# Unit 1 prepared in unit 0's loop step, and the feed-forward weights split on ScalarE and GpSimd

### What does this kernel compute?

```python
h = layernorm(x)                                   # over the 256 positions
q = rope(split_heads(Wq @ h + bq)); k = rope(split_heads(Wk @ c + bk)); v = split_heads(Wv @ c + bv)
p = softmax(q @ k.T / sqrt(16))                    # 8 heads of 16 channels, 256 x 256 scores
x = x + tanh(g_xattn) * (Wo @ (p @ v) + bo)
y = square(relu(layernorm(x) @ W_fc.T)) @ W_proj.T # 256 -> 1024 -> 256
for _ in range(5):                                 # integrate and fire
    mem = 0.9 * mem + y - (mem > 1); spikes += (mem > 1)
x = x + tanh(g_ffn) * spikes / 5
```

### What was edited?

Thirteen pieces of the first units get other slots (`FIRST` is added to the slot of a unit's piece, unit by unit). Unit 1's loads go to step -3, its normalization, its high halves and ScalarE's copies of its projections to step -2. The means of `wfc` follow unit 1's q projection on TensorE, the centring follows unit 1's rotation on VectorE. The high halves of `wproj` and `wfc` are copies on ScalarE behind `part2` of units 0 and 1; the low halves are differences on GpSimd, `wfc` in two pieces behind unit 1's last part, `wproj` in four pieces in the work of units 1 to 3. `parts` gets a second buffer. Each waiter has a semaphore of its own weight in place of the shared ones.

```diff
 EDGE = 4
 FIRST = {
+    "load_x": (0, -57, 0, 0), "load_ctx": (0, -61, 0, 0), "stats1": (0, -25, 0, 0),
+    "norm1": (0, -53, 0, 0), "xn_high": (0, -56, 0, 0), "xn_low": (0, -48, 0, 0),
+    "ctx_high": (0, -34, 0, 0), "k_out": (0, -45, 0, 0), "q_out": (0, -46, 0, 0),
+    "turned": (0, -2, 0, 0), "v_out": (5, 0, 0, 0), "part2": (0, -22, 0, 0), "rs1": (0, 0, 10, 0),
 }
...
+WPROJ_PARTS = 4
+WPROJ_PART = FF // 128 // WPROJ_PARTS
+WPROJ_BEHIND_ROPE = {1: 0, 2: 2, 3: 3}
...
-        parts = sb("parts", [128, 6, W], BF16)
+        parts = two("parts", [128, 6, W], BF16)
...
+            def wfc_rest():
+                pool.wait_ge(wfc_high, 1)
+                for n in range(2):
+                    nc.gpsimd.tensor_tensor(wfc_lo[:, n, :], wfc_sb[:, n, :],
+                                            wfc_hi[:, n, :].bitcast(F32), ALU.subtract
+                                            ).then_inc(wfc_low, 1)
+
+            def wproj_rest(part):
+                pool.wait_ge(wproj_high, 1)
+                rows = slice(WPROJ_PART * part, WPROJ_PART * (part + 1))
+                nc.gpsimd.tensor_tensor(wproj_lo[:, rows, :], wproj_sb[:, rows, :],
+                                        wproj_hi[:, rows, :].bitcast(F32), ALU.subtract
+                                        ).then_inc(wproj_low, 1)
...
                     if (u := due(i, s, 2, "rope")) and not vector_splits(u):
                         rotate_qk(pool, nc.gpsimd, u)
+                        if u.k in WPROJ_BEHIND_ROPE:
+                            wproj_rest(WPROJ_BEHIND_ROPE[u.k])
...
                         last_part(pool, nc.gpsimd, u)
+                        if u.k == 1:
+                            wfc_rest()
                     if u := due(i, s, 3, "ctx_low"):
...
+                        if u.k == 2:
+                            wproj_rest(1)
...
             def rectify(u, f):
+                if u.k == 0 and f == 0:
+                    act.wait_ge(wproj_low, WPROJ_PARTS)
...
-                        other = u.ahead(-1)
                         for b in range(NB):
-                            wait(act, stacked[other.par][b], other.pair_count(96, 96))
-                        nc.scalar.activation(parts[:, 0:6:3, :], qk[u.par][:, :, :], ACT.Copy
+                            wait(act, stacked[u.par][b], u.pair_count(96, 0))
+                        nc.scalar.activation(parts[u.par][:, 0:6:3, :], qk[u.par][:, :, :], ACT.Copy
                                              ).then_inc(p1_done, 1)
                     if u := due(i, s, 2, "part2"):
...
+                        if u.k == 0:
+                            act.wait_ge(s_wproj, 16)
+                            nc.scalar.activation(wproj_hi[:, :, :], wproj_sb, ACT.Copy).then_inc(wproj_high, 1)
+                        if u.k == 1:
+                            act.wait_ge(s_centred, 4)
+                            nc.scalar.activation(wfc_hi[:, :, :], wfc_sb, ACT.Copy).then_inc(wfc_high, 1)
...
                             if u.k == 0 and n == 0:
-                                act.wait_ge(s_split, 2)
+                                act.wait_ge(wfc_low, 2)
...
-                if i == -1:
-                    dve.wait_ge(s_mean, 1)
-                    for n in range(2):
-                        for f in range(2):
-                            cols = wfc_sb[:, n, f * 512:(f + 1) * 512]
-                            nc.vector.tensor_tensor(cols, cols, score_bank[f][:, :], ALU.subtract
-                                                    ).then_inc(s_centred, 1)
-                    dve.wait_ge(s_centred, 4)
-                    split(wfc_sb, wfc_hi, wfc_lo, 0)
-                if i == 0:
-                    split(wproj_sb, wproj_hi, wproj_lo, 1)
-
-            def split(raw, hi, lo, n):
-                dve.wait_ge(s_ffn, 32)
-                nc.vector.tensor_copy(hi[:, :, :], raw).then_inc(s_split, 1)
-                dve.wait_ge(s_split, 2 * n + 1)
-                nc.vector.tensor_tensor(lo[:, :, :], raw, hi[:, :, :].bitcast(F32),
-                                        ALU.subtract).then_inc(s_split, 1)
+
+            def centre_weights():
+                dve.wait_ge(s_mean, 1)
+                for n in range(2):
+                    for f in range(2):
+                        cols = wfc_sb[:, n, f * 512:(f + 1) * 512]
+                        nc.vector.tensor_tensor(cols, cols, score_bank[f][:, :], ALU.subtract
+                                                ).then_inc(s_centred, 1)
...
                                 ALU.mult).then_inc(turned_done, 1)
+                            if u.k == 1 and n == 1:
+                                centre_weights()
...
-                if i == -1:
-                    pe.wait_ge(s_ffn, 32)
-                    pe.wait_ge(s_const, 4)
-                    for f in range(2):
-                        for n in range(2):
-                            last = nc.tensor.matmul(score_bank[f][:, :], mean_sb[:, :],
-                                                    wfc_sb[:, n, f * 512:(f + 1) * 512],
-                                                    start=(n == 0), stop=(n == 1))
-                    last.then_inc(s_mean, 1)
+
+            def weight_means():
+                pe.wait_ge(s_wfc, 16)
...
                 project(ga, 0, xn_hi, xn_lo).then_inc(q_mm, 1)
+                if u.k == 1:
+                    weight_means()
...
                     if u.k == 0:
-                        pe.wait_ge(s_split, 4)
+                        pe.wait_ge(wfc_low, 2)
...
                             pe.wait_ge(s_gscaled, 1)
+                            pe.wait_ge(wproj_low, WPROJ_PARTS)
```

More of the change, by code:

```diff
@@ L213, in build @@
         ga, gb = bank("ga"), bank("gb")
-        s_wqk, s_w, s_small, s_ffn = sem("s_wqk"), sem("s_w"), sem("s_small"), sem("s_ffn")
-        s_const, s_split, s_gate, s_bvo, s_bias = (sem("s_const"), sem("s_split"), sem("s_gate"),
-                                                   sem("s_bvo"), sem("s_bias"))
+        s_wqk, s_w, s_small = sem("s_wqk"), sem("s_w"), sem("s_small")
+        s_wfc, wfc_high, wfc_low = sem("s_wfc"), sem("wfc_high"), sem("wfc_low")
+        s_wproj, wproj_high, wproj_low = sem("s_wproj"), sem("wproj_high"), sem("wproj_low")
+        s_const, s_gate, s_bvo, s_bias = sem("s_const"), sem("s_gate"), sem("s_bvo"), sem("s_bias")
         s_gscaled, s_half, s_ones = sem("s_gscaled"), sem("s_half"), sem("s_ones")
@@ L274, in first_rest @@
             wait(eng, p1_done, u.count(1, 1))
-            arith.tensor_tensor(qk[u.par][:, :, :], qk[u.par][:, :, :], parts[:, 0:6:3, :],
+            arith.tensor_tensor(qk[u.par][:, :, :], qk[u.par][:, :, :], parts[u.par][:, 0:6:3, :],
                                 ALU.subtract).then_inc(r1_done, 1)
@@ L279, in last_part @@
             wait(eng, p2_done, u.count(1, 1))
-            arith.tensor_tensor(parts[:, 2:6:3, :], qk[u.par][:, :, :], parts[:, 1:6:3, :],
+            arith.tensor_tensor(parts[u.par][:, 2:6:3, :], qk[u.par][:, :, :], parts[u.par][:, 1:6:3, :],
                                 ALU.subtract).then_inc(p3_done, 1)
@@ L300, in once @@
                         sp.dma_start(dst[:, :], src).then_inc(s_w, 16)
-                    sp.dma_start(wfc_sb, wfc.rearrange("(n p) f -> p n f", p=128)).then_inc(s_ffn, 16)
-                    sp.dma_start(wproj_sb, wproj.rearrange("(n p) f -> p n f", p=128)).then_inc(s_ffn, 16)
+                    sp.dma_start(wfc_sb, wfc.rearrange("(n p) f -> p n f", p=128)).then_inc(s_wfc, 16)
+                    sp.dma_start(wproj_sb, wproj.rearrange("(n p) f -> p n f", p=128)).then_inc(s_wproj, 16)
                     sp.wait_ge(s_const, 1)
@@ L316, in stack_parts @@
                     sp.dma_start(stack[u.par][n:KROWS:6, b, :, :, :],
-                                 parts[:, qp:kp + 4:3 + kp - qp, cols]).then_inc(stacked[u.par][b], 16)
+                                 parts[u.par][:, qp:kp + 4:3 + kp - qp, cols]).then_inc(stacked[u.par][b], 16)
             def body(i):
@@ L495, in body @@
                         wait(act, r1_done, u.count(1, 1))
-                        nc.scalar.activation(parts[:, 1:6:3, :], qk[u.par][:, :, :], ACT.Copy
+                        nc.scalar.activation(parts[u.par][:, 1:6:3, :], qk[u.par][:, :, :], ACT.Copy
                                              ).then_inc(p2_done, 1)
+                        if u.k == 0:
[4 more added lines that the diff above has]
+                            nc.scalar.activation(wfc_hi[:, :, :], wfc_sb, ACT.Copy).then_inc(wfc_high, 1)
                     if u := due(i, s, 1, "v_out"):
@@ L748, in once @@
                                      ).then_inc(s_bvo, 1)
-                if i == -1:
-                    pe.wait_ge(s_ffn, 32)
-                    pe.wait_ge(s_const, 4)
-                    for f in range(2):
-                        for n in range(2):
-                            last = nc.tensor.matmul(score_bank[f][:, :], mean_sb[:, :],
```

(12 more changed lines are left out.)

### What did one profiled run look like?

The page is one execution under the profiler, slowest core; times in us unless marked ns, Lnnn a source line. Parts: engine busy times, 40 slices in busy tenths (PEclk is TensorE's granted clock), DMA queues, the critical chain, the costliest instruction groups (busy, mean ns, idle before and its releaser), DMA issues.

```text
span 990.8 us, 21972 instructions
## 1 busy us (share of the span) xinstructions
PE 905.7 (91%) x7882; PEld 700.2 (71%) x7882; DVE 809.6 (82%) x1490; ACT 709.2 (72%) x1283; POOL 634.2 (64%) x390
## 2 busy tenths in 40 slices
PE   1758999999999999999999999999999999999986
PEld 1334677777777777777777777777777777788766
DVE  4699788888988888889888888898888889887533
ACT  2246777787778777878787777787777878787753
POOL 1535676776777767667767776677676767762342
PEclk9778999999999999999999999999999999999999
DMA  5424444443444444434444443444444444434110
GB/s 151 113 66 120 118 123 120 112 109 106 111 130 119 106 122 113 105 103 119 131 108 112 123 114 97 109 123 118 111 123 112 104 106 115 131 84 104 53 38 22
DMA packets 168642, 106.57 MB, mean 108 GB/s; under 512 B 25590, under 2 KB 160086, under 8 KB 168534
## 3 DMA queue, kind: packets, MB, share of 16 engines
q1 hardware_dynamic: 168534, 105.17, 40.8%
HBM read 36.11 MB, written 8.91 MB: 45 GB/s over the span
## 4 chain that ended last, share of the span: by engine, by line
DVE 31%; POOL 20%; PE 18%; issue 15%; ACT 9%; SPq 3%; DMA 1%; ACTq 0%; POOLq 0%; DVEq 0%
DVE cnt L626 12%; DVE mx L667 11%; POOL scaled L261 9%; POOL qk L270 6%; PE u_bank L859 4%; POOL hid_lo L401 4%; PE max L826 3%; PE score L842 3%; PE y_bank L895 3%; ACT qk L482 2%; DVE st L599 2%; ACT xn_hi L473 2%; ACT xh L515 2%; ACT probs L533 2%; ACT hid_hi L460 1%
## 5 line engine op out<-in xcount | busy, mean ns | idle before, releaser
L667 DVE TENSOR_REDUCE mx<-max 128x2 f32<-128x512 f32 x512 | 331.9, 683 | 38.0 <-PE max L826 35.8
L533 ACT ACTIVATE probs<-score 128x512 f32<-128x512 f32 x512 | 290.0, 595 | 99.7 <-PE score L842 92.7
L401 POOL TENSOR_TENSOR hid_lo<-hidden,hid_hi 128x512 fp32r<-128x512 f32 x128 | 201.1, 1571 | 168.9 <-ACT hid_hi L460 165.7
L826 PE MATMUL max<-stack 96*128 96x256 bf16 x1024 | 198.5, 282 | 32.6 <-DVE mx L667 29.2
L842 PE MATMUL score<-stack 99*128 99x256 bf16 x1024 | 176.9, 275 | 1.5 <-DMA stack<-mparts 1.5
L895 PE MATMUL y_bank<-wproj_hi,hid_hi 128*128 128x256 f32 x512 | 169.2, 331 | 0.0
L261 POOL TENSOR_TENSOR scaled<-qk,cos_sb 64x1024 f32<-64x1024 f32 x31 | 105.0, 3386 | 70.9 <-ACT qk L478 70.9
L826 PEld LDWEIGHTS max<-stack 96*128 96x128 bf16 x1024 | 74.1, 99 | 100.7 <-DVE mx L667 61.9
L626 DVE SCALAR_TENSOR_TENSOR cnt<-y_sb,cnt 128x512 f32<-128x512 f32 x128 | 143.3, 1120 | 0.5
L895 PE MATMUL y_bank<-wproj_hi,hid_lo 128*128 128x256 f32 x512 | 143.7, 281 | 0.0
L895 PE MATMUL y_bank<-wproj_lo,hid_hi 128*128 128x256 f32 x512 | 143.3, 280 | 0.0
(11 more groups left out here) (97 smaller groups left out, 1832.5 us busy)
## 6 DMA issues: line engine op xcount, KB each, us to landing
stack<-parts SPq DMA_DIRECT2D x384, 128.0 KB, 2.5
xa<-in_x SPq DMA_DIRECT2D x32, 256.0 KB, 3.0
ca<-in_ctx SPq DMA_DIRECT2D x32, 256.0 KB, 3.0
xr<-in_x SPq DMA_DIRECT2D x32, 256.0 KB, 2.9
oc<-usb SPq DMA_DIRECT2D x128, 64.0 KB, 2.5
rec<-scratch SPq DMA_DIRECT2D x128, 64.0 KB, 2.2
out<-fo SPq DMA_DIRECT2D x32, 256.0 KB, 2.3
sums<-usb SPq DMA_DIRECT2D x128, 4.0 KB, 2.1
```

What stands on the lines that cost most here:

```text
L401: nc.gpsimd.tensor_tensor(hid_lo[:, f, :, :], hid[f % 2], hid_hi[:, f, :, :].bitcast(F32), ALU.subtract).then_inc(lo_done, 1)
L533: nc.scalar.activation(probs[:, n % 8, :, :], score_bank[n % 2][:, :].rearrange("p (n t) -> p n t", n=2), ACT.Exp, scale=1.0 / D ** 0.5).t ...
L667: nc.vector.tensor_reduce(mx[u.par][:, :, n // H, n % H], max_bank[n % 2][:, :].rearrange("p (n t) -> p n t", n=2), AX.X, ALU.max, negate= ...
L826: last = nc.tensor.matmul(max_bank[n % 2][:, half * T:(half + 1) * T], q[0:KROWS, half * 128:half * 128 + 128], k[0:KROWS, :], start=True, ...
```

### How long did it take before?

| | us |
|---|---|
| median of 3 runs (lowest, highest) | 993.16 (989.56, 993.3) |
| profiled execution, its time | 992.65 |
| its span | 990.8 |

### What did the forecast say?

The prediction took VectorE to pace the fill and TensorE to be nearly always busy from 130 us. Gains of 17 us, less about 2, 2 and 1 to 2, left 11 to 13 us: 981 us, between 973 and 989.

### What happened to the run time?

Change in run time: -1.0%.

| | before | after |
|---|---|---|
| median, us | 993.18 (989.56 to 995.36, 6 runs) | 982.41 (982.15 to 984.78, 6 runs) |
| profiled execution, its time, us | 992.65 | 984.78 |
| its span, us | 990.8 | 983.0 |

The ratio, formed over all runs and so not exactly the quotient of the two medians, is 0.9900, with a 95% interval of 0.9886 to 0.9915: 8.4 to 11.3 us less. The profiled execution of the changed kernel is the slowest of its six, so its trace shows 7.8 us of the 10.8 between the medians.

A forecast was written before the change was run, and what follows sets the result against it.

The forecast's parts named there:

- Only the fill changes: From 130 us on TensorE is nearly always busy and left alone, so only the fill, paced by VectorE, was counted.
- The mean matmuls: On TensorE ahead of unit 0's last row maximum, which starts 5.28 us late; moving them earlier gains about 5.3 us.
- the sum: Gains by the first exponential: means 5.3, rotation about 3, split 5.9, so 14 us; with wproj's 3.5, 17 in all.
- Unit 1's rotation away from between unit 0's maxima: On VectorE its second half, 2.65 us, stands between unit 0's maxima; putting it ahead of them gains about 3 us.
- 5.9 us for the wait of the first exponential: Unit 0's first exponential waits 5.92 us for VectorE's wfc centring and split; 5.9 us counted for the split.
- 3.5 us for the wproj split: The split, 1.2 + 2.3 us on a VectorE full in that stretch, moves to ScalarE and GpSimd, gaining 3.5 us.
- Unit 0's first projection held back by 2 us behind unit 1's loads: In the fill, unit 1's two loads go ahead of the weights and delay unit 0's first projection about 2 us.
- the centring 2 us exposed: On VectorE the centring, 2.46 us, is partly exposed ahead of unit 0's maxima, costing about 2 us.
- 1 to 2 us for wfc's differences on GpSimd: GpSimd receives some 10 us of differences; the wfc part stands behind unit 1's splits, costing 1 to 2 us.
- The prediction's way to the slower side: GpSimd's differences ahead of unit 2's rotation delay the first exponential; with later weights, about 999 us; chance of slower 0.06.

### Why the prediction came out as it did

The prediction was 981 us, from 973 to 989, and faster by over 0.5%; measured were 982.41 us. The main cause of the gain is that two steps of the feed-forward weights' preparation, the column means on TensorE and the centring on VectorE, left the path to the first exponential for a stretch in which both engines wait for unit 0's parts and their transfers. An early unit 1 makes that room but brings nothing by itself: with it and the weights prepared as before the kernel took 993.78 us against 993.73. From there the means alone took the ratio to 0.9972, the centring to 0.9933, and the two splits, with intervals that overlap, to 0.9900. With the preparation moved but unit 1 left late and one buffer the kernel took 990.28 us against 993.73.

- **Only the fill changes: right.** From 134 us on the lead over the kernel before stays at 7.8 to 8.3 us up to the last exponential, and between 200 and 800 us TensorE is busy 578.72 us against 578.63.
- **The mean matmuls, 5.3 us by the sum: the mechanism right, the size too large.** The wait of the last maximum for them, 5.28 us, is gone. With unit 1 early, moving the means alone took the ratio from 1.0007 to 0.9972, some 3.5 us, and brought the end of the last maximum from 49.99 to 46.78 us.
- **Unit 1's rotation away from between unit 0's maxima, about 3 us: not seen in the time.** The 2.65 us of its second half there were some 1.2 us of work behind a GpSimd instruction that ended at 33.94 us. With unit 1 early alone the last maximum ended 1.42 us and the first exponential came 1.34 us earlier, but unit 1's maxima went to `mparts` at 77.90 us in place of 76.77, and the whole time stayed the same.
- **5.9 us for the wait of the first exponential, put down to moving the split to ScalarE and GpSimd: the size about right, the piece mostly another.** With means and centring early and both splits still on VectorE the first exponential comes at 52.95 us, against 53.39 with the splits moved. The part that mattered there is the centring: moved alone it took the exponential from 57.79 to 52.95 us, more than its own 2.46 us, since the split behind it then no longer meets GpSimd's scaling (4.25 us for the difference in place of 2.29). Undisturbed, the split takes 3.5 us on VectorE and ends at 52.85 us, just as the scores arrive. The ratio went from 0.9972 to 0.9933, some 3.9 us. Moving the wfc split as well took it to 0.9911; this step by itself is not clear of the noise (0.9911 to 0.9955 against 0.9895 to 0.9926), both together are.
- **3.5 us for the wproj split: mis-sized.** VectorE did not get that time to use: in the changed kernel it waits 1.77 us in the same place for ScalarE's copy of unit 3's q projection. With this split alone back on VectorE the kernel took 984.47 us, 2.1 us more, and the intervals of the two ratios overlap. Both splits together are worth 0.33% (0.9933 to 0.9900), of which the intervals leave little certain.
- **Unit 0's first projection held back by 2 us behind unit 1's loads, the centring 2 us exposed: neither came.** TensorE starts that projection at 9.44 us, against 9.54 before. Unit 0 is late on VectorE instead: its last part ends 4.45 us later than before, for three reasons. VectorE does unit 1's statistics and normalization first, after a wait for the constant tables that ends at 11.95 us; it does unit 1's low half between unit 0's steps; and two of unit 0's own steps last longer beside GpSimd (3.57 in place of 2.46 us for the rotation, 2.29 in place of 1.23 for the last part). Of that, 2.35 us are left at the first maximum. The centring ends at 32.98 us, before the first maximum's operands have landed at 33.37, and costs nothing.
- **1 to 2 us for wfc's differences on GpSimd: not there.** They end at 44.17 us, and the first exponential comes at 53.39. GpSimd's added work costs elsewhere, by lengthening what VectorE does beside it: unit 2's normalization takes 1.35 us in place of 0.73.
- **The second buffer of parts: missing from the sum.** With one buffer, all else as changed, the kernel took 987.35 us, a ratio of 0.9961 in place of 0.9900 and no better, within the noise, than with unit 1 late as well (0.9968). The bulk differences on GpSimd then hold back a 0.69 us inverse deviation that stands behind them, and the first exponential comes at 57.90 us. The prediction's way to the slower side, GpSimd's differences ahead of something wanted early, is therefore real, only that the wanted piece is this small one and not unit 2's rotation, and that the change's own new slot for it, ten later, put it there.

So the first exponential came 8.46 us earlier, close to the sum, and the total was near the forecast, but partly by luck: the means, the rotation and the wproj split were counted too high, the centring and wfc's differences cost nothing ahead of the first exponential, and unit 0 was held back on VectorE and not in its projection.

### What carries over to other kernels?

In a pipeline of in-order engines, preparation work is free only where the engine would wait anyway: look for what ends the wait in that slot before counting its busy time as gain, as with the centring under the transfers (free) and the wproj split (1.77 of 3.5 us given back as another wait). Moving bulk work to an idle engine puts it ahead of whatever small piece stands behind it there; check the slack of the small pieces, here 1.6 us for one of 0.69 us.

### What did the runs show of the hardware?

**Some VectorE instructions and GpSimd's shut each other out.** Each of these VectorE instructions started during a GpSimd one and ended after it by its own time alone, less 0.13 to 0.14 us, as if it had only then begun:

| VectorE instruction | alone, us | GpSimd ends at | it ends at | after that |
|---|---|---|---|---|
| copy 128x2048 (wfc_hi), kernel before | 1.21 | 58.35 | 59.43 | 1.08 |
| difference 128x1024 (last part of unit 0), after | 1.23 | 26.30 | 27.39 | 1.09 |
| product 32x1024 (unit 2's rotation), after | 1.21 | 56.05 | 57.13 | 1.08 |
| difference 128x2048 (wfc_lo), means alone early | 2.29 | 55.55 | 57.70 | 2.15 |

The other way round, GpSimd's scaling of 2.34 us takes 3.35 to 3.40 when VectorE was first with a piece of 1.2. The wait is inside the busy time of these rows and not in their idle time. The Trainium skill, "SBUF — State Buffer", section "Who interferes with whom", says that the two share a pair of ports which one instruction holds to its end, that a VectorE instruction with two SBUF inputs or in a two-port mode is concerned, and that the second to start "fully blocks". These rows agree with that rule; the maxima, whose input is not in SBUF, kept their 0.67 to 0.69 us beside GpSimd, and the centring, with one of its two inputs there, its 2.5 us.

**The clock in the fill differs between executions of nearly the same work.** From 60 to 70 us TensorE was granted less in the profiled run of the changed kernel (granted clock third from the end; 1.00 is 2.4 GHz, 0.50 is 1.2 GHz):

```profile
60.00:65.00 5.00, 4.87 (x32) 2.32 (x29) 3.71 (x11) 2.58 (x5) 3.78 (x4) 0.56 0.06 21
65.00:70.00 5.00, 4.26 (x30) 2.03 (x34) 4.46 (x9) 3.32 (x6) 3.35 (x2) 0.78 0.04 9
```

than in that of the kernel with the wproj split on VectorE, whose work up to there is the same but for three pieces of 1.26 us on GpSimd and one copy on ScalarE:

```profile
60.00:65.00 5.00, 4.27 (x35) 1.87 (x34) 4.79 (x13) 3.86 (x7) 3.78 (x4) 0.92 0.00 0
65.00:70.00 5.00, 4.17 (x37) 2.29 (x37) 4.90 (x11) 3.32 (x8) 2.56 (x2) 1.00 0.37 91
```

From the end of unit 2's rotation to unit 1's `mparts` the first took 14.36 us (57.13 to 71.49), the second 11.61 (56.41 to 68.02). At unit 0's copy of `y` 2.4 us of these 2.75 are left (134.14 against 131.72 us). That the clock makes this difference was not tried by itself.

The end of the kernel, where the pipeline empties, differs between executions as well, with nothing changed there: from unit 26's copy of `y` to unit 31's the eight profiled executions took 97.9 to 102.3 us (100.3 with the whole change, 101.8 with the wproj split on VectorE, whose whole times, 984.78 and 984.16 us, are therefore only 0.6 us apart). The whole time of one trace does not measure its fill; the medians and the times of single events do it better.
